# Writing attention's queries and keys once, and spreading them by GpSimd and DMA

## The chip, the cores and the metric

One core of one Trainium2 chip. The metric is the device time of one execution in microseconds (us), as the median of the runs; lower is better. The kernel before takes 546.99 us (median of three runs, 546.97 to 547.77).

## The reference

The input x is 32 sequences of 64 channels by 512 positions. The kernel computes two residual blocks, all in float32.

```python
# 1: windowed cross attention; 8 heads of 8 channels, window 16, padded 8 left and 7 right
x = x + tanh(g_xattn) * xattn(layernorm(x), ctx)
#    q = Wq @ layernorm(x) + bq;   k = Wk @ ctx + bk;   v = Wv @ ctx + bv
#    per head and position t: softmax over the 16 keys at t-8 .. t+7, then the mean of v, then Wo, bo
# 2: four streams of 128 features, mixed by a doubly stochastic 4x4 matrix per token
x = x + tanh(g_ffn) * ffn(layernorm(x))
#    logits = rmsnorm(x) @ W;  H_res = 50 Sinkhorn iterations;  H_pre, H_post = softmax
#    out = H_res mixed streams + H_post * ((H_pre mixed streams) @ W_branch)
```

## The kernel before

**Stages.** The 32 sequences are taken as 16 pairs; a pair's channels (2 x 64) fill the 128 partitions. The attention stage (0 to about 365 us) runs one pair after another. After it come the Sinkhorn iterations on VectorE and ScalarE (to about 516 us), and the mixing of the streams and the stores. The change touches the attention stage, and at the end of the kernel only where two small tiles lie.

**A pair.** Its 512 positions are cut into 16 blocks of 32, and four blocks make a group, so a pair has groups 0 to 3. A group's scores are eight matmuls (two records each in the trace for one 4-byte product): the stationary operand is a block of `q_bd`, 128 channels by 4 x 32 columns, the moving one a part of `k_bd`, 128 channels by 4 x 48 columns. Heads are kept apart by zeros. `q_bd[:, block, u, :]` holds queries only in the partitions 32u to 32u+31 and zero elsewhere; `k_bd[:, v, :]` holds keys only in the partitions of the heads with index v modulo 4. So one product gives the scores of all 8 heads and both sequences.

**Pipeline.** Each engine runs its own program over steps (pairs) and groups, and the programs meet in semaphores. In the step of pair s and group g TensorE computes the scores of group n, and the values of group n-2; VectorE the maxima and the subtraction of n, then the transposition of the probabilities of n-1; ScalarE the exponential of n, the copies `o_t` out of the values of n-2 and the mask for n+2; GpSimd scales `o_t` of n-3. Between the groups stands work for other pairs: the query product of the next pair s+1 behind group 0 (L511, into `a_ps`), its key product behind group 1 (L518, into `b_ps`), its value product behind group 2 (L526), and layer norm, logits and branch product of the pairs s-1 to s-3. `T` in this text is the start of the first scores of a pair.

**Queries and keys before.** ScalarE writes them from PSUM straight into the spread tiles. Behind group 0 it copies the queries in four instructions of 32 partitions each (L933) into `q_bd`, which has been zeroed once. Ahead of group 2 it writes the keys in four instructions over 128 partitions (L864), each with the mask of one v as its scale and a masked bias (`bk_head`). TensorE waits for both (`q_ev`, `k_ev`) ahead of group 0 of the pair (L420, L421), and the instructions behind that wait on its queue wait too.

**SP's queue.** SP issues all DMAs, in the order of its program: in step s the loads of x and ctx of pair s+2, the second load of x for s (`x_res`), the store of `xn2` of s-2, then, when the transposed values of s+1 are ready, four DMAs that spread them from `v_t` into `v_bd` (L389).

**GpSimd.** In a step: a small copy and the scaling of one group and the bias on `x_res` in g 0 (L1044), one scaling of `o_t` in each group (L1037), and in g 3 the normalisation of the input of pair s+2 (L328), whose output the next query product reads.

Of the kernel before, what the change touches and what calls it, by code (L numbers as in the profile page):

```python
# [29 lines left out]
ALU = mybir.AluOpType  # L30
# [3 lines left out]
P = 128  # L34
B, C, T = 32, 64, 512
HEADS, WINDOW = 8, 16
HD = C // HEADS
# [30 lines left out]

K_ID, K_MASK, K_TOK, K_HEAD = 0, P, P + KW, 2 * P + KW
NCONST = K_HEAD + V  # L70
NPICK = NS * P + 2 * (NS - 1)
# [55 lines left out]
def build(nc, x, ctxin, small, consts, pick_rows, w4, wl, wb, out, xn_dram):  # L127
    with ExitStack() as ctx:
# [19 lines left out]
        ident = consts_sb[:, K_ID:K_ID + P]  # L148
        head_mask = consts_sb[:, K_HEAD:K_HEAD + V]
# [3 lines left out]
        bk_head = sb("bk_head", [P, V])  # L153
        x_in = [sb(f"x_in{b}", [P, T]) for b in range(2)]
        ctx_in = [sb(f"ctx_in{b}", [P, T]) for b in range(2)]
        x_res = [sb(f"x_res{b}", [P, T]) for b in range(2)]
        xn = [sb(f"xn{b}", [P, T]) for b in range(2)]
        v_sb = [sb(f"v_sb{b}", [P, TP]) for b in range(2)]
        q_bd = [sb(f"q_bd{b}", [P, NTB, U, TB]) for b in range(2)]
        k_bd = [sb(f"k_bd{b}", [P, V, TP]) for b in range(2)]  # L160
# [21 lines left out]
        logit = sb("logit", [P, PAIRS, NLOG])  # L182
        hbd = [sb(f"hbd{b}", [P, QT, TB, NS]) for b in range(2)]
        gbd = [sb(f"gbd{b}", [P, QT, TB, NS]) for b in range(2)]
        h_tok = sb("h_tok", [P, PAIRS, NS, NS])
# [18 lines left out]

        NZERO = 13

# [5 lines left out]
        x_ld, c_ld, r_ld = sem2("x_ld"), sem2("c_ld"), sem2("r_ld")  # L212
        vx, xn_st = sem2("vx"), sem2("xn_st")
        st1_raw, st1, ln1_a, y1, nw1, xn_rdy = (sem(s) for s in ("st1_raw", "st1", "ln1_a", "y1", "nw1", "xn_rdy"))
# [125 lines left out]
        with nc.Block() as block:  # L340

            @block.sync
            def _(sp):
# [17 lines left out]
                def pair(s):  # L361
                    s2, s1, m1, m2 = s.at(2), s.at(1), s.at(-1), s.at(-2)

                    if s2.exists() and s.exists():
                        sp.wait_ge(xn_rdy, s.p + 1)
                        load_x(s2)
                        sp.wait_ge(v_mm, s.p + 1)
                        settle(sp)
                        load_ctx(s2)

                    if s.exists():
                        if m2.exists():
                            sp.wait_ge(x2_rdy, m2.p + 1)
                            settle(sp)
                        sp.dma_start(x_res[s.b][:], pick(x_pair, s)).then_inc(r_ld[s.b], 16)
                    if m2.exists():
                        sp.wait_ge(xn2_rdy, m2.p + 1)
                        sp.dma_start(pick(xn_pair, m2), xn2[m2.b][:]).then_inc(xn_st[m2.b], 16)
                    if s1.exists():
                        sp.wait_ge(vt, s1.p + 1)  # L380
                        settle(sp)
                        last = Group(s1.at(-2), NG - 1)
                        if s1.fixed and s1.p == 0:
                            sp.wait_ge(cleared, 3)
# [25 lines left out]
            def _(pe):  # L410
                pe.wait_ge(w_ld, 16)

                def scores(n):
# [5 lines left out]
                    if n.g == 0:  # L419
                        pe.wait_ge(q_ev, s.p + 1)  # L420
                        pe.wait_ge(k_ev, s.p + 1)  # L421

# [164 lines left out]
            def _(v):  # L587

                for t in k_bd:
                    v.memset(t[:, :, 0:PAD], 0.0).then_inc(zeroed, 1)  # L590
                    v.memset(t[:, :, PAD + T:TP], 0.0).then_inc(zeroed, 1)
                for t in v_sb:
# [7 lines left out]
                def clear():  # L600
# [15 lines left out]
                                    ALU.mult).then_inc(gain_rdy, 1)  # L616
                    v.tensor_tensor(bk_head[:], head_mask, small_sb[:, C_BK:C_BK + 1].broadcast_to([P, V]),
                                    ALU.mult).then_inc(gain_rdy, 1)
                    v.wait_ge(gain_rdy, 3)
                    v.wait_ge(zeroed, NZERO)  # L620
                    for t in (v_bd[0], q_bd[1], v_bd[1]):
                        v.memset(t[:], 0.0).then_inc(cleared, 1)
# [221 lines left out]
            def _(a):  # L844
# [6 lines left out]
                def pair(s):  # L851
                    s2, s1, m2, m3 = s.at(2), s.at(1), s.at(-2), s.at(-3)
                    for g in range(NG):
# [4 lines left out]
                        if g == 2 and s1.exists():  # L858
                            a.wait_ge(k_mm, s1.p + 1)
                            if s1.fixed and s1.p == 0:  # L860
                                a.wait_ge(gain_rdy, 3)
                                a.wait_ge(const_ld, 16)
                            for h in range(V):
                                ins = a.activation(k_bd[s1.b][:, h, PAD:PAD + T], b_ps[:], ACT.Identity,  # L864
                                                   scale=head_mask[:, h:h + 1], bias=bk_head[:, h:h + 1])
                            ins.then_inc(k_ev, 1)
                        if g == 3 and s1.exists():
# [56 lines left out]
                        if g == 0 and s1.exists():  # L924
                            a.wait_ge(q_mm, s1.p + 1)
                            if s1.fixed and s1.p < 2:

                                a.wait_ge(cleared if s1.p else zeroed, 3 if s1.p else NZERO)
# [90 lines left out]
            def _(pool):  # L1019
                pool.memset(q_bd[0][:], 0.0).then_inc(zeroed, 1)  # L1020

                def pair(s):
                    s2, m1, m2 = s.at(2), s.at(-1), s.at(-2)
                    for g in range(NG):
                        n = Group(s, g)
                        if g == 0 and m2.exists():
                            pool.wait_ge(st2, m2.p + 1)
                            settle(pool)
                            pool.tensor_copy(row(mv_all, m2), mv2[m2.b][:]).then_inc(mvc, 1)
                        if g == 3 and s2.exists() and not (s2.fixed and s2.p == 0):  # L1030
                            normalise_input(pool, s2)
# [7 lines left out]
                        if g == 0 and m1.exists():  # L1039
                            if m1.fixed and m1.p == 0:  # L1040
                                pool.wait_ge(gain_rdy, 3)
                            pool.wait_ge(r_ld[m1.b], m1.uses * 16)
# [105 lines left out]
```

## Time and profile before

| | |
|---|---|
| median of the runs | 546.99 us |
| span of the profiled execution | 543.9 us (its own time stands in no view; the median is 3.1 us above the span) |
| TensorE (PE) busy | 381.3 us (70%) |
| VectorE (DVE) busy | 448.6 us (82%) |
| ScalarE (ACT) busy | 408.8 us (75%) |
| GpSimd (POOL) busy | 139.9 us (26%) |
| HBM read and written | 17.59 MB and 8.39 MB |

The page and every view come from one execution. Busy shares are averages over stages with different limits: over the whole span VectorE is the fullest engine, since the Sinkhorn stage keeps it at nine tenths or more for some 135 us, in which TensorE is nearly idle. What the change is worth has to be read from the attention stage alone. In all rows times are us from the start of the span unless marked ns.

### The profile page before, as it was taken

To read this page: it belongs to the slowest core of one execution; us is meant where nothing else is said; L and a number is where in the kernel's file an instruction comes from. 1 tells how busy PE (TensorE), PEld (TensorE's weight loads), DVE (VectorE), ACT (ScalarE), POOL (GpSimd) and SP (SyncE) were. 2 spreads that over 40 slices of the span, in tenths; PEclk is the share of its full clock that TensorE was granted. 3 is DMA by queue.
4 is the path that set the end of the run, shared out by engine and by line. 5 is a ranking of instruction groups with operands and counts; after the bars stand their busy time and mean duration, and the time that the engine had idled before them with its cause. 6 is when DMAs were issued, how large, how long until landed. Compare 5 with 4: busy or idle time off the path is not lost.

```text
span 543.9 us, 9288 instructions
## 1 busy us (share of the span) xinstructions
PE 381.3 (70%) x2308; PEld 331.2 (61%) x2308; DVE 448.6 (82%) x1108; ACT 408.8 (75%) x1319; POOL 139.9 (26%) x197
## 2 busy tenths in 40 slices
PE   3788889999999999999999998765203333200376
PEld 1576778878878878878878888655202222200376
DVE  5588888798798798798797788359999999999966
ACT  5589889989989989989989985336786666759900
POOL 1231422332322322322322302200203333340033
PEclk9699999999999999999999999865555555555599
DMA  4202320311321311311311201046000000000018
GB/s 137 79 18 63 99 71 30 100 51 49 99 58 40 98 56 42 98 46 52 98 43 56 62 21 40 19 145 185 0 1 1 1 0 0 0 0 1 1 58 253
DMA packets 23737, 30.87 MB, mean 57 GB/s; under 512 B 2720, under 2 KB 11168, under 8 KB 23712
## 3 DMA queue, kind: packets, MB, share of 16 engines
q1 hardware_dynamic: 23712, 30.59, 18.7%
q8 instruction: 10, 0.16, 0.1%
q14 instruction: 15, 0.12, 0.1%
HBM read 17.59 MB, written 8.39 MB: 48 GB/s over the span
## 4 chain that ended last, share of the span: by engine, by line
PE 32%; ACT 28%; DVE 26%; issue 12%; POOL 1%; ACTq 0%; DMA 0%; DVEq 0%; SPq 0%; POOLq 0%
PE o_ps L449 14%; DVE m L785 11%; ACT o_t L913 6%; DVE sums L779 6%; PE s_ps L435 5%; ACT prob L895 4%; ACT lns L978 4%; PE o_ps L470 4%; ACT k_bd L864 4%; ACT q_bd L933 3%; PE s_ps L565 3%; DVE negmax L640 2%; ACT recs L983 2%; ACT s_ps L921 2%; PE a_ps L479 2%
## 5 line engine op out<-in xcount | busy, mean ns | idle before, releaser
L449 PE MATMUL o_ps<-v_bd,prob_t 128*128 128x132 f32 x1024 | 131.9, 280 | 23.4 <-ACT o_t L913 22.1
L449 PEld LDWEIGHTS o_ps<-v_bd,prob_t 128*128 128x128 f32 x1024 | 123.0, 190 | 33.7 <-issue 27.7
L435 PEld LDWEIGHTS s_ps<-k_bd,q_bd 128*128 128x128 f32 x512 | 87.4, 193 | 23.1 <-issue 23.1
L640 DVE TENSOR_REDUCE negmax<-s_ps 128x16 f32<-128x768 f32 x64 | 60.7, 949 | 45.4 <-PE s_ps L435 45.0
L435 PE MATMUL s_ps<-k_bd,q_bd 128*128 128x192 f32 x512 | 96.0, 331 | 0.0
L785 DVE TENSOR_TENSOR m<-m,recs 128x80 f32<-128x80 f32 (+1 forms) x294 | 87.0, 323 | 5.3 <-ACT recs L983 4.9
L978 ACT ACTIVATE lns<-sums 128x20 f32<-128x20 f32 (+1 forms) x294 | 59.3, 219 | 32.4 <-DVE sums L779 25.0
L659 DVE STREAM_TRANSPOSE prob_t<-prob 128x1024 f32<-128x1024 f32 x64 | 76.0, 1188 | 0.0
L554 PE MATMUL s_ps<-z_all,gbd 128*128 (+1 forms) x112 | 26.8, 420 | 66.9 <-ACT z_all L998 56.1
L895 ACT ACTIVATE prob<-prob 128x768 f32<-128x768 f32 x64 | 54.3, 848 | 22.0 <-DVE prob L645 21.9
L913 ACT COPY o_t<-o_ps 32x128 f32<-32x128 f32 x256 | 65.5, 256 | 2.2
L554 PEld LDWEIGHTS s_ps<-z_all,gbd 128*128 128x128 f32 x112 | 23.6, 314 | 70.0 <-issue 59.0
L645 DVE TENSOR_TENSOR prob<-s_ps,negmax 128x768 f32<-128x768 f32 x64 | 61.3, 957 | 2.7
L983 ACT ACTIVATE recs<-lns 128x20 f32<-128x20 f32 (+1 forms) x294 | 55.3, 215 | 3.1
L1037 POOL TENSOR_TENSOR o_t<-o_t,rden 128x128 f32<-128x128 f32 x64 | 26.0, 406 | 98.9 <-DVE rden L653 95.6
L921 ACT COPY s_ps<-consts_sb 128x768 f32<-128x768 f32 x62 | 48.9, 789 | 0.0
L933 ACT ACTIVATE q_bd<-a_ps,small_sb 32x512 f32<-32x512 f32 x64 | 43.4, 678 | 5.4 <-PE a_ps L511 4.5
L864 ACT ACTIVATE k_bd<-b_ps,bk_head,consts_sb 128x512 f32<-128x512 f32 x64 | 44.6, 783 | 0.1
L779 DVE TENSOR_REDUCE sums<-m 128x20 f32<-128x80 f32 x147 | 39.0, 293 | 1.7
L470 PEld LDWEIGHTS o_ps<-wl_sb,xr_t 128*128 128x128 f32 x128 | 31.1, 327 | 4.9 <-ACT xr_t L885 3.1
L470 PE MATMUL o_ps<-wl_sb,xr_t 128*128 128x24 f32 x128 | 30.8, 379 | 3.6 <-ACT xr_t L885 2.3
L776 DVE TENSOR_REDUCE sums<-m 128x20 f32<-128x80 f32 x150 | 31.1, 236 | 1.7
(130 smaller groups left out, 533.1 us busy)
## 6 DMA issues: line engine op xcount, KB each, us to landing
v_bd<-v_t SPq DMA_DIRECT2D x64, 70.1 KB, 2.0
x_in<-x SPq DMA_DIRECT2D x16, 256.0 KB, 2.8
ctx_in<-ctx SPq DMA_DIRECT2D x16, 256.0 KB, 2.8
x_res<-x SPq DMA_DIRECT2D x16, 256.0 KB, 3.2
xn_scratch<-xn SPq DMA_DIRECT2D x16, 256.0 KB, 2.0
out<-z_all SPq DMA_DIRECT2D x16, 256.0 KB, 2.8
pick_sb<-pick SPq DMA_DIRECT2D x1, 259.0 KB, 3.5
w_sb<-w SPq DMA_DIRECT2D x1, 256.0 KB, 3.2
```

The source lines that it names most:

```text
L435: mm = pe.matmul(s_ps[n.b][:, h, e * V * KW:(e + 1) * V * KW], q_bd[s.b][:, tb].rearrange("p u t -> p (u t)"), k_bd[s.b][:, :, t0:t0 + KW] ...
L449: mm = pe.matmul(o_ps[:, e, 0:U * VW], prob_t[n.b][:, k, e, :], v_bd[s.b][:, :, n.g * GT + e + k, :], start=(k == 0), stop=(k == 1))
L470: mm = pe.matmul(l_ps, xr_t[m.b][:, j:QT * P:NS], wl_sb[:, j, :], start=(j == 0), stop=(j == NS - 1))
L640: v.tensor_reduce(negmax[n.b][:].rearrange("p (h a) -> p h a", h=2), scores, AX.X, ALU.max, negate=True).then_inc(mx, 1)
L659: v.transpose(prob_t[m.b][:].rearrange("p k e (a t) -> p k (e a) t", t=TB), prob[m.b][:].rearrange("p a (k s) -> p k a s", k=2)).then_inc( ...
L779: v.tensor_reduce(sums[:, streams[k]], cols(m4, streams[k]), AX.X, ALU.add).then_inc(red[k], 1)
L785: v.tensor_tensor(m4[:, g], m4[:, g], over(recs, g), ALU.mult).then_inc(mul[k], 1)
L864: ins = a.activation(k_bd[s1.b][:, h, PAD:PAD + T], b_ps[:], ACT.Identity, scale=head_mask[:, h:h + 1], bias=bk_head[:, h:h + 1])
L895: a.activation(prob[n.b][:, :, 0:KW], prob[n.b][:, :, 0:KW], ACT.Exp, scale=SCALE).then_inc(ex, 1)
L913: ins = a.copy(dst.rearrange("p (e u) d -> p e u d", u=U), o_all[r, :, :, h * HD:(h + 1) * HD])
L978: a.activation(lns[:, g], sums[:, g], ACT.Ln, scale=1.0 / LIFT).then_inc(lnd[k], 1)
L983: a.activation(recs[:, g], lns[:, g], ACT.Exp, scale=-1.0).then_inc(rec[k], 1)
```

## The change

Queries and keys are written once, plain, into new tiles `q_sb` and `k_sb` of 128x512 each, by one ScalarE instruction each with the ordinary bias. SP then copies the keys of each of the 16 heads and sequences (8 partitions by 2 KB) into its place in `k_bd`, and TensorE waits for these DMAs. GpSimd multiplies the queries by the mask of each 32-partition group and writes all four parts of `q_bd`, zeros included. SP's new DMAs stand ahead of those of `v_bd`; GpSimd's multiplies stand at g 1 of a step, ahead of the scaling of that group. `k_bd` is now zeroed whole at the start and `q_bd` no longer. `hbd` and `gbd`, of the later stages, move into `q_bd[0]`.

```diff
+        q_sb = [sb(f"q_sb{b}", [P, T]) for b in range(2)]
+        k_sb = [sb(f"k_sb{b}", [P, T]) for b in range(2)]
...
-        hbd = [sb(f"hbd{b}", [P, QT, TB, NS]) for b in range(2)]
-        gbd = [sb(f"gbd{b}", [P, QT, TB, NS]) for b in range(2)]
+        hbd, gbd = ([q_bd[0][:, 4 * (2 * k + b):4 * (2 * k + b) + 4].rearrange("p t u r -> p t (u r)")
+                    .rearrange("p t (a i) -> p t a i", a=TB) for b in range(2)] for k in range(2))
...
@@ sync, in the step of pair s, ahead of the DMAs of v_bd @@
+                    if s1.exists():
+                        sp.wait_ge(k_ev, s1.p + 1)
+                        settle(sp)
+                        if s1.at(-2).exists():
+                            sp.wait_ge(sc, s1.at(-1).p * NG)
+                        else:
+                            sp.wait_ge(zeroed, NZERO)
+                        settle(sp)
+                        for h in range(U * V):
+                            r = slice(HD * h, HD * h + HD)
+                            sp.dma_start(k_bd[s1.b][r, h % V, PAD:PAD + T], k_sb[s1.b][r, :]).then_inc(kx[s1.b], 16)
...
@@ tensor, ahead of group 0 @@
-                        pe.wait_ge(q_ev, s.p + 1)
-                        pe.wait_ge(k_ev, s.p + 1)
+                        pe.wait_ge(q_spread, s.p + 1)
+                        pe.wait_ge(kx[s.b], s.uses * 16 * U * V)
...
@@ vector, at the start @@
-                for t in k_bd:
-                    v.memset(t[:, :, 0:PAD], 0.0).then_inc(zeroed, 1)
-                    v.memset(t[:, :, PAD + T:TP], 0.0).then_inc(zeroed, 1)
+                v.memset(k_bd[0][:], 0.0).then_inc(zeroed, 1)
...
-                    v.tensor_tensor(bk_head[:], head_mask, small_sb[:, C_BK:C_BK + 1].broadcast_to([P, V]),
-                                    ALU.mult).then_inc(gain_rdy, 1)
...
-                    for t in (v_bd[0], q_bd[1], v_bd[1]):
+                    for t in (v_bd[0], v_bd[1]):
                         v.memset(t[:], 0.0).then_inc(cleared, 1)
...
@@ scalar, g 2 @@
-                            for h in range(V):
-                                ins = a.activation(k_bd[s1.b][:, h, PAD:PAD + T], b_ps[:], ACT.Identity,
-                                                   scale=head_mask[:, h:h + 1], bias=bk_head[:, h:h + 1])
-                            ins.then_inc(k_ev, 1)
+                            if s1.at(-2).exists():
+                                a.wait_ge(kx[s1.b], (s1.uses - 1) * 16 * U * V)
+                            a.activation(k_sb[s1.b][:], b_ps[:], ACT.Identity,
+                                         bias=small_sb[:, C_BK:C_BK + 1]).then_inc(k_ev, 1)
...
@@ scalar, g 0 @@
                             if s1.at(-2).exists():
-                                a.wait_ge(sc, s1.at(-1).p * NG)
-                            for u in range(U):
-                                r = slice(TB * u, TB * u + TB)
-                                ins = a.activation(q_bd[s1.b][r, :, u, :],
-                                                   a_ps[r, :].rearrange("p (a t) -> p a t", t=TB),
-                                                   ACT.Identity, bias=small_sb[r, C_BQ:C_BQ + 1])
-                            ins.then_inc(q_ev, 1)
+                                a.wait_ge(q_spread, s1.p - 1)
+                            a.activation(q_sb[s1.b][:], a_ps[:], ACT.Identity,
+                                         bias=small_sb[:, C_BQ:C_BQ + 1]).then_inc(q_ev, 1)
...
@@ gpsimd @@
-                pool.memset(q_bd[0][:], 0.0).then_inc(zeroed, 1)
+                pool.memset(k_bd[1][:], 0.0).then_inc(zeroed, 1)
+
+                def spread_queries(s):
+                    pool.wait_ge(q_ev, s.p + 1)
+                    settle(pool)
+                    if s.fixed and s.p == 0:
+                        pool.wait_ge(const_ld, 16)
+                    if s.at(-2).exists():
+                        pool.wait_ge(sc, s.at(-1).p * NG)
+                    settle(pool)
+                    for u in range(U):
+                        ins = pool.tensor_scalar(q_bd[s.b][:, :, u, :], q_sb[s.b][:].rearrange("p (a t) -> p a t", t=TB),
+                                                 group_mask[:, u:u + 1], 1.0, ALU.mult, ALU.mult)
+                    ins.then_inc(q_spread, 1)
...
+                        if g == 1 and s1.exists():
+                            spread_queries(s1)
```

`settle` increments a semaphore that nobody waits for.

## Rows read from the trace of the kernel before

**Rows 1.** The page: the span in 40 equal slices, tenths of a slice.

```profile
PE   3788889999999999999999998765203333200376
...
PEclk9699999999999999999999999865555555555599
DMA  4202320311321311311311201046000000000018
```

**Rows 2.** Busy us of each engine (and instructions), then granted clock, DMA share, GB/s.

```profile
186.00:229.00 43.00, 41.09 (x263) 35.67 (x262) 36.11 (x59) 38.68 (x97) 12.34 (x21) 1.00 0.20 62
```

**Rows 3.** Waits from 100 to 340 us: who waited for whom, us, times, longest.

```profile
DVE negmax L640 <- PE s_ps L435: 29.1, 25, 2.3
...
PE o_ps L449 <- ACT o_t L913: 11.3, 22, 0.9
```

**Rows 4.** Timeline of PE over one pair: start, us, instruction, idle before it.

```profile
217.72 1.46 PE L435 MATMUL s_ps<-k_bd,q_bd 128*128 128x192 f32 x8
...
219.86 2.08 PE L449 MATMUL o_ps<-v_bd,prob_t 128*128 128x132 f32 x16 [0.67 <-ACT o_t L913]
...
225.67 2.06 PE L449 MATMUL o_ps<-v_bd,prob_t 128*128 128x132 f32 x16
...
238.22 1.46 PE L435 MATMUL s_ps<-k_bd,q_bd 128*128 128x192 f32 x8
```

**Rows 5.** Timeline of ACT in that pair, and v_sb's group in the view by line.

```profile
224.01 2.75 ACT L933 ACTIVATE q_bd<-a_ps,small_sb 32x512 f32<-32x512 f32 x4
...
230.39 2.79 ACT L864 ACTIVATE k_bd<-b_ps,bk_head,consts_sb 128x512 f32<-128x512 f32 x4
...
L871 ACT ACTIVATE v_sb<-a_ps,small_sb 128x512 f32<-128x512 f32 x4 | 2.7, 687 | 0.1
```

**Rows 6.** Timeline of SP's DMA queue, one DVE row, and v_bd's time to landing.

```profile
3.07 0.43 SPq L345 DMA_DIRECT2D x_in<-x  x1
3.54 0.43 SPq L348 DMA_DIRECT2D ctx_in<-ctx  x1
...
218.29 0.70 DVE L681 STREAM_TRANSPOSE v_t<-v_sb 128x544 f32<-128x544 f32 x1
...
219.16 2.42 SPq L389 DMA_DIRECT2D v_bd<-v_t  x4
...
228.94 0.36 SPq L378 DMA_DIRECT2D xn_scratch<-xn  x1
...
DMA to landing us min/median/max: 1.9/2.0/3.3
```

**Rows 7.** Clock in a stretch of the drain (columns as Rows 2), and PE there.

```profile
341.27 3.33 PE L449 MATMUL o_ps<-v_bd,prob_t 128*128 128x132 f32 x16 [2.03 <-ACT o_t L913]
...
342.00:343.00 1.00, 1.00 (x6) 1.00 (x6) 0.90 (x2) 0.00 (x0) 0.00 (x0) 0.50 0.00 0
...
345.00:346.00 1.00, 0.09 (x1) 0.12 (x2) 0.10 (x1) 0.95 (x4) 0.67 (x2) 0.88 0.00 0
```

**Rows 8.** POOL's two kinds of tensor_scalar, and DVE's transposition o_c.

```profile
L328 POOL TENSOR_SCALAR xn<-x_in,mv,ln 128x512 f32<-128x512 f32 x4 | 8.3, 2083 | 0.8 <-POOL ln L325 0.8
...
225.07 1.57 POOL L1044 TENSOR_SCALAR x_res<-x_res,gains 128x512 f32<-128x512 f32 x1
...
235.03 0.71 DVE L636 STREAM_TRANSPOSE o_c<-o_t 128x512 f32<-128x512 f32 x1
```

**Rows 9.** Timeline of PE: first key product, first scores of pairs 0, 2 and 15.

```profile
9.43 1.68 PE L518 MATMUL b_ps<-ctx_in,w_sb 128*128 128x512 f32 x2
...
15.66 1.48 PE L435 MATMUL s_ps<-k_bd,q_bd 128*128 128x192 f32 x4
...
54.44 1.46 PE L435 MATMUL s_ps<-k_bd,q_bd 128*128 128x192 f32 x8
...
320.12 1.46 PE L435 MATMUL s_ps<-k_bd,q_bd 128*128 128x192 f32 x8
```

More of the change, by code:

```diff
@@ L67 @@
 NSMALL = C_BASE + NLOG
-K_ID, K_MASK, K_TOK, K_HEAD = 0, P, P + KW, 2 * P + KW
-NCONST = K_HEAD + V
+K_ID, K_MASK, K_TOK, K_GROUP = 0, P, P + KW, 2 * P + KW
+NCONST = K_GROUP + U
 NPICK = NS * P + 2 * (NS - 1)
@@ L148, in build @@
         ident = consts_sb[:, K_ID:K_ID + P]
-        head_mask = consts_sb[:, K_HEAD:K_HEAD + V]
+        group_mask = consts_sb[:, K_GROUP:K_GROUP + U]
         ident_bf = sb("ident_bf", [P, P], BF16)
@@ L152, in build @@
         gains = sb("gains", [P, 8])
-        bk_head = sb("bk_head", [P, V])
         x_in = [sb(f"x_in{b}", [P, T]) for b in range(2)]
@@ L203, in build @@
         m_ps = [s_ps[0][:, 0, :], s_ps[1][:, 0, :], s_ps[0][:, 1, :], s_ps[1][:, 1, :]]
-        NZERO = 13
+        NZERO = 10
         small_ld, w_ld, const_ld, wf_ld = (sem(s) for s in ("small_ld", "w_ld", "const_ld", "wf_ld"))
@@ L212, in build @@
         x_ld, c_ld, r_ld = sem2("x_ld"), sem2("c_ld"), sem2("r_ld")
-        vx, xn_st = sem2("vx"), sem2("xn_st")
+        kx, vx, xn_st = sem2("kx"), sem2("vx"), sem2("xn_st")
+        q_spread = sem("q_spread")
         st1_raw, st1, ln1_a, y1, nw1, xn_rdy = (sem(s) for s in ("st1_raw", "st1", "ln1_a", "y1", "nw1", "xn_rdy"))
@@ L383, in pair @@
                         if s1.fixed and s1.p == 0:
-                            sp.wait_ge(cleared, 3)
+                            sp.wait_ge(cleared, 2)
                         if last.exists():
@@ L616, in clear @@
                                     ALU.mult).then_inc(gain_rdy, 1)
-                    v.tensor_tensor(bk_head[:], head_mask, small_sb[:, C_BK:C_BK + 1].broadcast_to([P, V]),
-                                    ALU.mult).then_inc(gain_rdy, 1)
-                    v.wait_ge(gain_rdy, 3)
+                    v.wait_ge(gain_rdy, 2)
                     v.wait_ge(zeroed, NZERO)
-                    for t in (v_bd[0], q_bd[1], v_bd[1]):
+                    for t in (v_bd[0], v_bd[1]):
                         v.memset(t[:], 0.0).then_inc(cleared, 1)
@@ L859, in pair @@
                             a.wait_ge(k_mm, s1.p + 1)
-                            if s1.fixed and s1.p == 0:
-                                a.wait_ge(gain_rdy, 3)
-                                a.wait_ge(const_ld, 16)
-                            for h in range(V):
-                                ins = a.activation(k_bd[s1.b][:, h, PAD:PAD + T], b_ps[:], ACT.Identity,
-                                                   scale=head_mask[:, h:h + 1], bias=bk_head[:, h:h + 1])
-                            ins.then_inc(k_ev, 1)
+                            if s1.at(-2).exists():
+                                a.wait_ge(kx[s1.b], (s1.uses - 1) * 16 * U * V)
+                            a.activation(k_sb[s1.b][:], b_ps[:], ACT.Identity,
+                                         bias=small_sb[:, C_BK:C_BK + 1]).then_inc(k_ev, 1)
                         if g == 3 and s1.exists():
@@ L925, in pair @@
                             a.wait_ge(q_mm, s1.p + 1)
-                            if s1.fixed and s1.p < 2:
-                                a.wait_ge(cleared if s1.p else zeroed, 3 if s1.p else NZERO)
                             if s1.at(-2).exists():
-                                a.wait_ge(sc, s1.at(-1).p * NG)
-                            for u in range(U):
-                                r = slice(TB * u, TB * u + TB)
-                                ins = a.activation(q_bd[s1.b][r, :, u, :],
-                                                   a_ps[r, :].rearrange("p (a t) -> p a t", t=TB),
-                                                   ACT.Identity, bias=small_sb[r, C_BQ:C_BQ + 1])
-                            ins.then_inc(q_ev, 1)
+                                a.wait_ge(q_spread, s1.p - 1)
+                            a.activation(q_sb[s1.b][:], a_ps[:], ACT.Identity,
+                                         bias=small_sb[:, C_BQ:C_BQ + 1]).then_inc(q_ev, 1)
                         if g == 0 and m2.exists():
@@ L1019, in _ @@
             def _(pool):
-                pool.memset(q_bd[0][:], 0.0).then_inc(zeroed, 1)
+                pool.memset(k_bd[1][:], 0.0).then_inc(zeroed, 1)
[11 more added lines that the diff above has]
+                    ins.then_inc(q_spread, 1)
                 def pair(s):
-                    s2, m1, m2 = s.at(2), s.at(-1), s.at(-2)
+                    s2, s1, m1, m2 = s.at(2), s.at(1), s.at(-1), s.at(-2)
                     for g in range(NG):
@@ L1040, in pair @@
                             if m1.fixed and m1.p == 0:
-                                pool.wait_ge(gain_rdy, 3)
+                                pool.wait_ge(gain_rdy, 2)
                             pool.wait_ge(r_ld[m1.b], m1.uses * 16)
@@ L1116 @@
         consts[p, K_MASK + t:K_MASK + t + WINDOW] = 0.0
-        consts[p, K_HEAD + (p // HD) % V] = 1.0
+        consts[p, K_GROUP + p // TB] = 1.0
         consts[p, K_TOK + (p // NS) * NS:K_TOK + (p // NS) * NS + NS] = 1.0
```

## The prediction

> **What bounds the kernel now.** I read the page first: engine totals and the slices of the span. TensorE (PE) is busy 9 tenths or more from the seventh slice to the twenty-fourth, at full clock [rows 1]: that is the attention stage. ScalarE looks just as full, so the next view is the busy time in a stretch of two pairs in its middle [rows 2]: PE works 41.09 us of 43.00, ScalarE (ACT) 38.68, VectorE (DVE) 36.11, GpSimd (POOL) 12.34. Then the waits: PE loses 11.3 us in 22 waits, over nearly twelve pairs, for o_t, which ACT copies out of PSUM; most of DVE's own idle time is PE's scores [rows 3]. So PE bounds the stage, with just under 1 us of slack a pair. Last I read the timeline of one pair, and call T the start of its first scores: 217.72, and 238.22 for the next, a period of 20.5 us [rows 4]. In it PE stands once, for 0.67 us, ahead of the values at 219.86 [rows 4]. That wait comes from a chain through the copy of xr_t, not from the query or key copies.
>
> So the 8 key and query instructions that ACT sheds are worth little by themselves, and what decides is whether keys and queries still arrive before PE asks for them.
>
> **The change, part by part.**
>
> *ScalarE.* Four query copies take 2.75 us and four key copies 2.79 us [rows 5]; one plain copy with a bias costs 0.69 us, as v_sb's does [rows 5]. ACT sheds 2.75 + 2.79 - 2 x 0.69 = 4.2 us a pair. PE was the bound, so this frees at most PE's slack, 0.9 us a pair, and 0.2 of it surely, a small second wait of the odd group. I cost it at nothing as long as something later than ACT sets the period.
>
> *Keys: 16 DMAs in SP's queue.* This is the decisive part. In the kernel before, the keys are ready when ACT's fourth copy ends, and PE asks for them at 238.22. The first copy starts at 230.39 [rows 5], so a single one would end at 231.08: the DMAs have 238.22 - 231.08 = 7.1 us. They need: the hand-overs ACT to SP and DMA to PE, 0.3 us together (SP issues its first DMA of v_bd 0.17 us after the transposition it waits for ended at 218.99) [rows 6]; 15 steps from the first issue to the last; and a landing, 2.0 us in the median for v_bd [rows 6]. The step has no row of its own. The nearest two: four DMAs of v_bd, inside SBUF like the new ones, take 2.42 us, 0.61 each [rows 6]; loads with rows of 2 KB like the new ones follow each other at 3.07 and 3.54, 0.47 each [rows 6]. The new ones share the place with one and the row size with the other, so I take the middle, 0.54, with both ends for the range. The transfer takes 0.3 + 15 x 0.54 + 2.0 = 10.4 us (9.35 to 11.45) and has 7.1. Keys come 3.3 us late, and PE, in order, holds everything behind that wait: scores, values, and through them the next key product.
>
> That makes a loop. From T to ACT's key copy the kernel before takes 230.39 - 217.72 = 12.67 us. PE's 0.67 us wait is in it and goes, since after a long stall o_t is ready; one copy of 0.69 is added: 12.7. The path in it is PE's scores, values, query product, scores, logits and values, then ACT's o_t, mask and z_all copies; nothing that ACT sheds lies on it, because at that point ACT waits for the values that end at 225.67 + 2.06 = 227.73 [rows 4]. The period becomes 12.7 + 10.4 = 23.1 us (22.05 to 24.15), against 20.5.
>
> *The clock.* PE has then finished its pair by T + 19.8 and stands still for more than 3 us. In the trace, after PE had stood for 2.03 us ahead of the values at 341.27, the granted clock was 0.50 of full speed, 1.2 instead of 2.4 GHz, in the microsecond from 342, and back at 0.88 in that from 345; those values took 3.33 us instead of 2.06 [rows 7]. A stall at least as long, in every pair, should do the same: 1.3 us more on PE, and PE's first 9 us after T are on the loop. The period is 24.4 us. If the clock holds, it is 23.1.
>
> *Other work in SP's queue.* Behind the 16 DMAs stand v_bd's four and the next loads. v_bd's first issue moves from T + 22.0 behind the last key issue, near T + 21; its values are asked for two groups into the next pair, so nothing waits. Ahead of them stands the store of xn2, issued at 228.94, T + 11.2 [rows 6], before the keys are ready at T + 12.7. Neither counts. The 256 KB that the keys move are small beside a DMA share that is mostly 1 to 3 tenths [rows 1].
>
> *Queries: four masked multiplies on POOL.* A tensor_scalar over 128x512 with one operation takes 1.57 us (x_res), with two 2.08 us (xn, the mean of four) [rows 8]; the new ones have two, so I take 2.08, 8.3 us for four. POOL reaches them after x_res, at 226.64, T + 8.9 [rows 8], and is done at T + 17.2, ahead of PE's need at T + 19.8 and far ahead of the keys at T + 23.1. Queued behind them are two of POOL's scalings of o_t, 0.4 us each, which DVE wants for its transposition o_c at 235.03, T + 17.3 [rows 8]; they end near T + 18.0. DVE waits 0.7 us there, which the key stall covers; without that cover it would cost up to 0.7 us a pair. The next input is normalised on POOL only after ACT's g 3 step, later still.
>
> *Memsets, constants, shared buffers.* One larger memset on DVE and one on POOL at the start, one less later on; they lie beside the first loads, 0. hbd and gbd lie in a tile that is idle by then, 0.
>
> *The first pairs.* The key product of pair 0 ends at 11.11 [rows 9]; with the copy the keys leave ACT at 11.9 and land at 11.9 + 10.4 = 22.3, where scores started at 15.66 [rows 9]. The next two intervals lack the logits and the branch product of a finished pair, some 2 us: 10.7 + 10.4 = 21.1 for the first, in whose first microseconds PE was at low clock before too, and with 1.3 us for the clock 22.4 for the second. So pair 2 starts at 22.3 + 21.1 + 22.4 = 65.8, against 54.44 [rows 9].
>
> *Sum.* Pair 15 starts at 65.8 + 13 x 24.4 = 383.0 instead of 320.12 [rows 9], 62.9 us later. What follows it, the drain and the Sinkhorn and mixing stages, issues the same instructions. The page's span is 543.9 us and the median of the runs 546.99, 3.1 us more, which I keep: 546.99 + 62.9 = 610.
>
> **The rivals.**
>
> *Keys late, clock holds.* Speaks for it: waits of about 1 us leave the clock at 1.0 in the steady stage [rows 2]. Against it: the stall is three times that. 22.3 + 2 x 21.1 + 13 x 23.1 = 364.8, plus 44.7 us: 592.
>
> *Keys hidden, so faster.* Place: the same 7.1 us between the key copy and PE's scores. If the step is 0.32 us or less, 0.3 + 15 x 0.32 + 2.0 fits, and ACT's relief is all that is left: between 0.2 and 0.9 us a pair over 14 pairs, 3 to 13 us, less what POOL's 0.7 us takes back; I put it at 541. For it: PE's slack is there [rows 3]. Against it: no issue rows come that close together, 0.47 is the least I take from the trace [rows 6]. The Trainium skill, DMA: Bandwidth & Descriptors, section Issuing engines are not separate DMA queues, says that the sequencer's time to start a DMA is usually small relative to the DMA itself. By that rule the transfer would be little more than one landing and the result this rival; the row of v_bd, 0.61 us an issue beside 2.0 us to land, times 16, is why I give it little.
>
> *GpSimd sets the pace.* It overtakes the keys only if a masked multiply takes over 3.8 us, for instance because its output is strided; its nearest row is a little over half of that [rows 8]. At 4.2 us each the queries come at T + 25.7, with the clock a period of 27: near 645.
>
> *Issues dearer in a burst of 16 than in one of 4.* At 0.7 us a step the period is 26.8, pair 15 starts near 419: 645 again.
>
> **How the numbers follow.** Keys late with the clock falling 0.62; keys late, clock holding 0.20; keys hidden 0.05 (of it 0.01 no change); GpSimd 0.04; dearer bursts 0.09. Forecast 610. Lower end: step 0.47 and clock held, 21.25 + 2 x 20.05 + 13 x 22.05 = 348.0, 575. Upper end: step 0.61 with the low clock, 23.35 + 22.15 + 23.45 + 13 x 25.45 = 399.8, 627, and up to 632 if the low clock lasts somewhat longer than in its row. Some 0.18 lies outside. Within 0.2% is about what a measurement can tell from no change: faster 0.04, same 0.01, slower 0.95.
>
> **What would show it.** Between key copy and first scores of each pair some 10 us, filled by 16 issues; PE's largest wait a DMA's, named k_bd, 3 us or more a pair; the start of pairs 24 us apart; granted clock under 1.0 behind each stall; ACT near 14 us busy a pair; POOL near 15, its multiplies 2.1 us, done before the keys. I would be wrong if the issues were under 0.35 us apart, if a single key DMA took much longer to land than v_bd's, or if PE's wait named GpSimd.

## The result, and the profile after

The changed kernel takes 652.36 us (median of 4 runs, 651.53 to 654.35) against 547.38 for the kernel before beside it: a ratio of 1.1918, with an interval of 1.1886 to 1.195. It is 105 us slower. The forecast was slower too, but 610 us with a range of 575 to 632: the time lies 20 us above the range. The mechanism of the forecast is in the trace; two terms of its sum were too small.

The page of the changed kernel, parts of it, as in [rows 1], and the group of GpSimd's new multiplies:

```profile
span 652.6 us, 9597 instructions
...
PE 414.9 (64%) x2308; PEld 364.5 (56%) x2308; DVE 450.5 (69%) x1103; ACT 344.7 (53%) x1223; POOL 185.1 (28%) x261
...
PE   3549578696886968869687696876852123310086
...
PEclk9588797897978979789797897979555555555589
...
L1030 POOL TENSOR_SCALAR q_bd<-q_sb,consts_sb 128x512 f32<-128x512 f32 x64 | 45.3, 727 | 24.0 <-ACT q_sb L934 24.0
```

The attention stage now fills 29 slices of a longer span. Where TensorE (PE) had a row of nines it alternates, and so does its clock. ScalarE (ACT) is busy 344.7 us instead of 408.8: the change does what it says, 64 us of ScalarE are gone. PE issues as many matmuls as before and is busy 34 us longer.

The waits from 100 to 400 us, as in [rows 3] (who waited for whom, us, times, longest):

```profile
POOL mv_all L1041 <- DVE mv L705: 123.9, 11, 11.6
ACT prob L901 <- DVE prob L654: 119.1, 33, 8.3
DVE negmax L649 <- PE s_ps L448: 101.5, 24, 7.8
...
PE s_ps L448 <- DMA k_bd<-k_sb: 54.4, 10, 5.7
```

The last of these rows is the one that matters: PE waits for the key DMAs, 5.4 us a pair, and DVE in turn for PE's scores. The rows of ACT and POOL are waits for DVE. No row has PE waiting for GpSimd (POOL), or for o_t for long.

One pair of the steady stage in the timeline, all engines, answering to [rows 4 to 6] and [rows 8]:

```profile
209.42 2.92 PE L448 MATMUL s_ps<-k_bd,q_bd 128*128 128x192 f32 x8 [5.44 <-DMA k_bd<-k_sb]
...
212.13 2.91 PE L462 MATMUL o_ps<-v_bd,prob_t 128*128 128x132 f32 x16
...
218.12 1.57 POOL L1058 TENSOR_SCALAR x_res<-x_res,gains 128x512 f32<-128x512 f32 x1
...
219.67 2.85 POOL L1030 TENSOR_SCALAR q_bd<-q_sb,consts_sb 128x512 f32<-128x512 f32 x4
...
223.42 0.69 ACT L871 ACTIVATE k_sb<-b_ps,small_sb 128x512 f32<-128x512 f32 x1
...
224.51 10.73 SPq L391 DMA_DIRECT2D k_bd<-k_sb  x16
...
235.44 2.43 SPq L402 DMA_DIRECT2D v_bd<-v_t  x4
236.71 2.92 PE L448 MATMUL s_ps<-k_bd,q_bd 128*128 128x192 f32 x8 [5.45 <-DMA k_bd<-k_sb]
```

The period is 236.71 - 209.42 = 27.3 us, against 20.5 before [rows 4]. It has two legs. From PE's first scores to the end of ACT's key copy: 224.11 - 209.42 = 14.7 us. From there through 16 issues and the last landing to PE's next scores: 236.71 - 224.11 = 12.6 us, of which 10.73 are issues. The last of the 16 issues starts near 234.6 (235.24 less 0.625), so its keys land about 2.1 us later, as v_bd's do [rows 6]. The scores behind the stall take 2.92 us instead of 1.46. The queries are ready at 222.52, 8.7 us before PE comes to its wait and 14 us before it uses them.

The view of the stretch (columns as [rows 2]) and the view of the line of the key DMAs:

```profile
209.42:236.71 27.29, 21.79 (x124) 19.26 (x125) 17.55 (x27) 14.38 (x38) 9.00 (x14) 0.88 0.21 58
208.00:209.00 1.00, 0.00 (x0) 0.00 (x0) 0.00 (x0) 0.00 (x0) 0.00 (x0) 0.50 0.09 18
209.00:210.00 1.00, 0.58 (x2) 0.59 (x3) 0.00 (x0) 0.00 (x0) 0.00 (x0) 0.50 0.46 106
214.00:215.00 1.00, 1.00 (x10) 1.00 (x10) 1.00 (x3) 0.64 (x1) 0.00 (x0) 0.98 0.00 0
215.00:216.00 1.00, 1.00 (x5) 0.52 (x4) 1.00 (x2) 0.95 (x5) 0.00 (x0) 1.00 0.00 0
...
L391 SPq DMA_DIRECT2D k_bd<-k_sb x256: 624/625/850, 12.1 to 425.4; - x128
```

The granted clock is already 0.50 in the microsecond from 208, before PE resumes at 209.42, and it is back in that from 214, some 4.6 us behind PE's first scores. An issue takes 625 ns, with the gap behind it 10.93 / 16 = 0.68 us (from 224.51 to v_bd's first at 235.44).

### The profile page after: what moved, and what is told of

Its sections match the earlier page's. It is cut to its first block, busy times and chain, and to the rows that moved or that the text cites. A ratio compares the mean times of both kernels' runs of the same rounds, so it can differ in the third digit from the quotient of the medians.

```text
span 652.6 us, 9597 instructions
## 1 busy us (share of the span) xinstructions
PE 414.9 (64%) x2308; PEld 364.5 (56%) x2308; DVE 450.5 (69%) x1103; ACT 344.7 (53%) x1223; POOL 185.1 (28%) x261
## 4 chain that ended last, share of the span: by engine, by line
PE 39%; DVE 18%; SPq 16%; ACT 12%; issue 10%; DMA 4%; ACTq 0%; DVEq 0%
SPq L391 16%; PE o_ps L462 14%; PE s_ps L448 12%; DVE m L794 9%; DVE sums L788 5%; PE o_ps L483 4%; ACT lns L977 4%; DMA k_bd<-k_sb 3%; PE a_ps L524 2%; PE s_ps L578 2%; ACT o_t L919 2%; ACT recs L982 2%; ACT k_sb L871 1%; ACT z_all L866 1%; PE a_ps L492 1%
## 5 line engine op out<-in xcount | busy, mean ns | idle before, releaser
L448 PE MATMUL s_ps<-k_bd,q_bd 128*128 128x192 f32 x512 | 117.1, 380 | 85.3 <-DMA k_bd<-k_sb 54.4
L448 PEld LDWEIGHTS s_ps<-k_bd,q_bd 128*128 128x128 f32 x512 | 102.8, 225 | 113.2 <-issue 112.9
L462 PE MATMUL o_ps<-v_bd,prob_t 128*128 128x132 f32 x1024 | 144.3, 297 | 6.5 <-ACT o_t L919 4.7
L462 PEld LDWEIGHTS o_ps<-v_bd,prob_t 128*128 128x128 f32 x1024 | 140.1, 210 | 12.2 <-issue 11.0
L567 PE MATMUL s_ps<-z_all,q_bd 128*128 (+1 forms) x128 | 30.3, 420 | 106.7 <-ACT z_all L997 55.8
L567 PEld LDWEIGHTS s_ps<-z_all,q_bd 128*128 128x128 f32 x128 | 26.9, 315 | 110.1 <-issue 99.2
L1030 POOL TENSOR_SCALAR q_bd<-q_sb,consts_sb 128x512 f32<-128x512 f32 x64 | 45.3, 727 | 24.0 <-ACT q_sb L934 24.0
L1041 POOL COPY mv_all<-mv 128x2 f32 (+1 forms) x16 | 3.0, 184 | 172.8 <-DVE mv L705 172.8
L927 ACT COPY s_ps<-consts_sb 128x768 f32<-128x768 f32 x62 | 48.9, 789 | 0.0
```

What stands on the lines that cost most here:

```text
L448: mm = pe.matmul(s_ps[n.b][:, h, e * V * KW:(e + 1) * V * KW], q_bd[s.b][:, tb].rearrange("p u t -> p (u t)"), k_bd[s.b][:, :, t0:t0 + KW] ...
L462: mm = pe.matmul(o_ps[:, e, 0:U * VW], prob_t[n.b][:, k, e, :], v_bd[s.b][:, :, n.g * GT + e + k, :], start=(k == 0), stop=(k == 1))
```

## The experiments

**Each half alone.** First the keys by DMA, with the queries written by ScalarE as before:

```diff
 # the changed kernel, with:
-                                a.wait_ge(q_spread, s1.p - 1)
-                            a.activation(q_sb[s1.b][:], a_ps[:], ACT.Identity,
-                                         bias=small_sb[:, C_BQ:C_BQ + 1]).then_inc(q_ev, 1)
+                                a.wait_ge(sc, s1.at(-1).p * NG)
+                            for u in range(U):
+                                r = slice(TB * u, TB * u + TB)
+                                ins = a.activation(q_bd[s1.b][r, :, u, :],
+                                                   a_ps[r, :].rearrange("p (a t) -> p a t", t=TB),
+                                                   ACT.Identity, bias=small_sb[r, C_BQ:C_BQ + 1])
+                            ins.then_inc(q_ev, 1)
...
-                        if g == 1 and s1.exists():
-                            spread_queries(s1)
...
```

> Queries are written by ScalarE as in the kernel before (four copies, no GpSimd multiplies); keys still go by 16 DMAs. Theory: the key transfer alone makes the loop (ScalarE's key copy, 16 issues, landing, TensorE's first scores), so the time stays at 652 us within 3, and the pairs stay 27.3 us apart. Rival: GpSimd's multiplies are part of the cost (the scaling of o_t queued behind them, a path to SBUF shared with VectorE); then this kernel is more than 5 us faster than the changed one.

It took 659.26 us (one run). The whole loss is here, and a little more: GpSimd's multiplies are no part of the cost, so the rival is out, but the time missed the expected 652 by 7 us. The timeline shows the same 5.4 us stall and a period of 269.53 - 242.05 = 27.5 us:

```profile
242.05 2.92 PE L448 MATMUL s_ps<-k_bd,q_bd 128*128 128x192 f32 x8 [5.45 <-DMA k_bd<-k_sb]
...
269.53 2.92 PE L448 MATMUL s_ps<-k_bd,q_bd 128*128 128x192 f32 x8 [5.44 <-DMA k_bd<-k_sb]
```

Pair 2 starts at 77.20 instead of 74.23, and pair 15 at 433.58 instead of 427.49: of the 7 us, 3.0 lie in the first pairs and 3.1 in the 13 periods after them. What makes these longer is not shown.

Then the queries by GpSimd, with the keys written by ScalarE as before:

```diff
 # the kernel before, with:
+                            a.activation(q_sb[s1.b][:], a_ps[:], ACT.Identity,
+                                         bias=small_sb[:, C_BQ:C_BQ + 1]).then_inc(q_ev, 1)
...
-                        pe.wait_ge(q_ev, s.p + 1)
+                        pe.wait_ge(q_spread, s.p + 1)
...
+                        if g == 1 and s1.exists():
+                            spread_queries(s1)
...
```

> The other half alone: ScalarE writes queries once and GpSimd spreads them, keys are written by ScalarE's four masked copies as before. Theory: four multiplies of 0.73 us end far ahead of TensorE's need, so no loss; ScalarE sheds 2 us a pair of which little is on TensorE's path: 543 to 548 us. Rival as above: clearly slower than the kernel before, 552 us or more.

541.96 us, ratio 0.9908 (0.9876 to 0.9941): this half is a gain of 1%, and its median is 1 us below the expected range. Its steady period is still 20.5 us; the larger part of the gain lies in the start, where pair 2 begins at 51.21 instead of 54.44.

**Fewer key DMAs.** Three kernels issue 8, 12 and 10 of the 16.

```diff
-                        for h in range(U * V):
+                        for h in range(8):
...
-                        pe.wait_ge(kx[s.b], s.uses * 16 * U * V)
+                        pe.wait_ge(kx[s.b], s.uses * 16 * 8)
...
```

> Leaves out part of the computation: only the first 8 of 16 key DMAs of a pair are issued, the keys of the second sequence of each pair stay zero. Theory: each issue is worth 0.68 us of transfer, 8 fewer take 12.6 us down to 7.2, which is what TensorE leaves between the key copy and its scores in the kernel before (7.1): the stall and the low clock behind it go, 541 to 552 us. Rival, the landing is what is slow (a single small DMA lands late, whatever stands ahead of it): at least 600 us.

545.56 us, ratio 0.996 (0.9942 to 0.9978). With 8 issues less, the whole loss of 105 us is gone: what is slow is the row of issues, not the landing of one small DMA.

> Leaves out the last 4 of the 16 key DMAs of a pair. By the changed kernel's own timeline the transfer is 12.6 us and an issue 0.68: 4 fewer give 9.9, a stall of 2.7 us instead of 5.45. Theory, low clock follows the stall: 24.6 us a pair, 1.7 of it for the clock, 610 us within 6. Rival, a stall of under 3 us leaves the clock alone: 22.9 a pair, 585 us within 6.

> Leaves out the last 6 of the 16 key DMAs of a pair. The transfer is 8.5 us, the stall 1.4. Theory: a stall of this size leaves the clock at 2.4 GHz, as waits of 1 us did before the change: 13.0 + 8.5 = 21.5 us a pair, 562 us within 5. Rival: the clock falls here too, 23.2 a pair, 588 us within 5.

Twelve took 603.59 us and ten 572.07 (one run each). Twelve is 0.4 us under the range that was expected if the low clock follows the stall (604 to 616), and far from the other. PE in two pairs of it, with the DMA issues between them, and in two of the kernel with ten:

```profile
232.74 1.99 PE L448 MATMUL s_ps<-k_bd,q_bd 128*128 128x192 f32 x8 [2.77 <-ACT s_ps L927]
234.53 3.25 PE L462 MATMUL o_ps<-v_bd,prob_t 128*128 128x132 f32 x16
...
247.09 8.07 SPq L391 DMA_DIRECT2D k_bd<-k_sb  x12
...
256.63 1.99 PE L448 MATMUL s_ps<-k_bd,q_bd 128*128 128x192 f32 x8 [2.63 <-ACT s_ps L927]
```

```profile
234.31 1.56 PE L448 MATMUL s_ps<-k_bd,q_bd 128*128 128x192 f32 x8 [1.29 <-DMA k_bd<-k_sb]
235.71 1.98 PE L462 MATMUL o_ps<-v_bd,prob_t 128*128 128x132 f32 x16
...
241.98 3.40 PE L462 MATMUL o_ps<-v_bd,prob_t 128*128 128x132 f32 x16
...
257.30 1.56 PE L448 MATMUL s_ps<-k_bd,q_bd 128*128 128x192 f32 x8 [1.17 <-DMA k_bd<-k_sb]
...
264.88 2.06 PE L462 MATMUL o_ps<-v_bd,prob_t 128*128 128x132 f32 x16
```

With twelve the stall is 2.7 us, each steady pair has values of about 3.25 us that lie for the most part at the low clock, and the period is 23.9. (The view puts the wait down to a ScalarE copy, L927, but that one writes the mask of a later group; the last of the 12 issues starts at 254.5, and with 2.0 us to land its keys are there at 256.6.) The step from one issue to the next is (8.07 - 0.625) / 11 = 0.68 us, with 16 of them (10.73 - 0.625) / 15 = 0.67: a longer row of issues does not make each one dearer. With ten the stall is 1.3 us and the low clock comes in every second pair, eight microseconds after the stall: the values take 3.40 us in one pair and 2.06 in the next, and the pairs stand 23.0 and 21.4 us apart in turn. So neither theory of the last run holds alone: the prices of both nearly occur, in turn (21.5 and 23.2 us were expected), and 572 lies between 562 and 588.

**Does the low clock cost what it seems?** PE gets something to do while it waits:

```diff
+WARM = 24
...
+                    warm = n.g == 0 and s.at(-1).exists()
+                    if warm:
+                        pe.wait_ge(mk, n.n - 1)
+                        for k in range(WARM):
+                            pe.matmul(s_ps[n.b][:, 0, 400:496], w4_sb[:, 3, :], w4_sb[:, 2, 0:96], start=True, stop=True,
+                                      skip_group_check=True)
                     if n.g == 0:
                         pe.wait_ge(q_spread, s.p + 1)
                         pe.wait_ge(kx[s.b], s.uses * 16 * U * V)
...
```

> The changed kernel, with 24 products that nobody reads (96 columns each, into columns of the score bank that no score uses) on TensorE between the end of a pair and its wait for the keys; they replace idling and should fill 5.3 of the 5.45 us stall. Theory: the clock then stays at 2.4 GHz, the first scores of a pair take 1.46 us and its first values 1.98 instead of 2.92 and 2.9, so that each of 15 intervals shrinks by 2 us or a little more: 618 to 626 us, pairs 25.2 us apart. Rival: the low clock lies beside other waits on the loop and only the transfer counts: 645 us or more.

638.01 us, ratio 1.1643 (1.1604 to 1.1683): between the two forecasts, and in neither. The added products write into the bank of the scores, so only the time is meant here; the other instructions are the same. Two of its pairs in the view of stretches, with one microsecond of the first, then values of the first and the second pair in the timeline:

```profile
176.70:203.70 27.00, 26.64 (x172) 23.64 (x173) 17.57 (x27) 14.46 (x38) 9.02 (x14) 0.94 0.20 60
229.10:254.60 25.50, 25.13 (x172) 22.56 (x172) 17.58 (x27) 14.47 (x38) 9.02 (x14) 1.00 0.22 63
...
187.00:188.00 1.00, 1.00 (x4) 0.48 (x4) 0.96 (x2) 0.48 (x4) 1.00 (x3) 0.50 0.00 0
```

```profile
184.40 2.93 PE L469 MATMUL o_ps<-v_bd,prob_t 128*128 128x132 f32 x16
...
229.14 1.57 PE L455 MATMUL s_ps<-k_bd,q_bd 128*128 128x192 f32 x8
...
241.49 0.69 ACT L878 ACTIVATE k_sb<-b_ps,small_sb 128x512 f32<-128x512 f32 x1
...
254.66 1.54 PE L455 MATMUL s_ps<-k_bd,q_bd 128*128 128x192 f32 x8
```

Where the clock stays up, the period is 25.5 us: 242.18 - 229.14 = 13.0 to the end of the key copy and 12.5 for the transfer. The same leg took 14.7 in the changed kernel, so the low clock costs 1.7 us a pair there, and this was shown by taking it away. But of the 13 intervals from pair 2 to pair 15 only five are like that, 24.0 to 25.5 us long. In the other eight, 26.9 to 27.2 us long, the clock falls about 8 us behind the first scores: in the one shown its mean is 0.94 although PE is busy 26.64 of 27.00 us (with the added products), and values in the middle take 2.93 us. The clock fell there without an idle stretch ahead of it. Why, no run here settles.

**What makes an issue dear?** Two kernels keep 16 DMAs and change what each moves: 16 partitions instead of 8, and half of each row.

```diff
 # the changed kernel, with:
-                            r = slice(HD * h, HD * h + HD)
+                            r = slice(2 * HD * (h // 2), 2 * HD * (h // 2) + 2 * HD)
```

> Copies 16 partitions in each of the 16 key DMAs instead of 8 (two heads together), so wrong keys stand beside the right ones; only its time is meant. Theory: an issue in SP's queue costs 0.625 us whatever the partitions, so the time stays at 652 us within 4. Rival: 8 partitions leave half of the 16 DMA engines unused and that makes an issue dearer; then the issues fall to v_bd's 0.58 us or less, pairs come at least 0.7 us closer together, 642 us or less.

```diff
-                            sp.dma_start(k_bd[s1.b][r, h % V, PAD:PAD + T], k_sb[s1.b][r, :]).then_inc(kx[s1.b], 16)
+                            sp.dma_start(k_bd[s1.b][r, h % V, PAD:PAD + T // 2], k_sb[s1.b][r, 0:T // 2]).then_inc(kx[s1.b], 16)
```

> Copies only the first 256 of 512 positions of the keys (1 KB a row instead of 2 KB), the rest stays zero. Theory: bytes do not count, neither in the issue nor in the landing: 652 us within 4. Rival: the landing of 16 DMAs in a row is bound by what they move; then the transfer shortens by 1 us or more and the time falls below 640.

Half the bytes: 654.37 us, issues of 625 ns, and the first scores of each pair within 0.3 us of where they were (236.71 and 427.49 in both traces). For the issues bytes don't count; PE's stall is 5.28 us instead of 5.45, so the landing may be 0.2 us shorter, and the pairs come no closer. Twice the partitions: 652.00 us, the number that the theory gave, for another reason. The line of its DMAs, a pair, and the clock in it:

```profile
L391 SPq DMA_DIRECT2D k_bd<-k_sb x256: 512/589/742, 12.3 to 420.4; - x128
...
231.79 2.92 PE L448 MATMUL s_ps<-k_bd,q_bd 128*128 128x192 f32 x8 [4.75 <-DMA k_bd<-k_sb]
234.50 3.58 PE L462 MATMUL o_ps<-v_bd,prob_t 128*128 128x132 f32 x16
...
247.41 10.02 SPq L391 DMA_DIRECT2D k_bd<-k_sb  x16
...
257.62 2.42 SPq L402 DMA_DIRECT2D v_bd<-v_t  x4
...
259.03 2.92 PE L448 MATMUL s_ps<-k_bd,q_bd 128*128 128x192 f32 x8 [4.73 <-DMA k_bd<-k_sb]
...
237.00:238.00 1.00, 1.00 (x7) 1.00 (x7) 1.00 (x2) 0.67 (x1) 0.00 (x0) 0.61 0.00 0
```

An issue of 16 partitions takes 589 ns, one of 8 partitions 625. So the theory's premise, 0.625 us whatever the partitions, is wrong. The step is now (10.02 - 0.589) / 15 = 0.63 us. That is close to v_bd's, whose issues take 0.59 us each: (2.42 - 0.59) / 3 = 0.61 with 32 partitions. So most of what sets the new DMAs apart from v_bd's is that they have only 8 partitions. The Trainium skill, DMA: Bandwidth & Descriptors, section Why a DMA increments its semaphore by 16 and not by 1, says that a DMA issued this way uses the largest number of engines, up to 16, that divides its outermost dimension, and that the issuing sequencer itself writes what is then missing of the increment of 16. The 36 ns between 8 and 16 partitions would fit that, but no run here shows the write itself or what it costs. The 16 issues take 10.02 us instead of 10.73 and the stall is 0.7 us shorter. Yet the steady pairs stay 27.2 to 27.3 us apart: the values behind the stall take 3.58 us instead of 2.91. The clock is still low for most of the microsecond from 237, until some 6.0 us behind the first scores at 231.79, where it was 4.6 in the changed kernel. PE resumed earlier, the low clock did not end earlier, and the gain went into slow matmuls.

**Two queues.** Eight of the DMAs move behind ScalarE's key copy:

```diff
-                        for h in range(U * V):
+                        for h in range(8):
...
+                            a.wait_ge(k_ev, s1.p + 1)
+                            if s1.at(-2).exists():
+                                a.wait_ge(sc, s1.at(-1).p * NG)
+                            else:
+                                a.wait_ge(zeroed, NZERO)
+                            for h in range(8, U * V):
+                                r = slice(HD * h, HD * h + HD)
+                                a.dma_start(k_bd[s1.b][r, h % V, PAD:PAD + T], k_sb[s1.b][r, :]).then_inc(kx[s1.b], 16)
```

> The same 16 key DMAs, 8 issued by SP and 8 by ScalarE right behind its key copy. Theory: what is long is the row of issues, not the moving of the data; two queues side by side take 0.4 + 7 x 0.68 + 2.0 = 7.2 us, about what TensorE leaves (7.1), so the stall and the low clock go; ScalarE pays 8 x 0.6 = 5 us a pair for it, more than the 4.2 it shed, ahead of its exponential of group 2: 548 to 565 us. Rival: both queues share what generates the transfers, the 16 issues take as long as in one queue: 640 us or more.

630.49 us, ratio 1.1506 (1.1433 to 1.1579): neither. The timeline:

```profile
234.52 5.70 ACTq L880 DMA_DIRECT2D k_bd<-k_sb  x8
234.65 5.95 SPq L391 DMA_DIRECT2D k_bd<-k_sb  x8
...
240.34 0.84 ACT L909 ACTIVATE prob<-prob 128x768 f32<-128x768 f32 x1 [5.93 <-issue]
...
242.34 3.48 PE L462 MATMUL o_ps<-v_bd,prob_t 128*128 128x132 f32 x16 [4.20 <-ACT o_t L927]
```

The transfer is as short as the theory had it: two queues issue side by side, 5.95 / 8 = 0.74 us an issue on SP and 5.70 / 8 = 0.71 on ACT against 10.73 / 16 = 0.67 on SP alone, and PE's wait for keys is gone. What the theory left out is what stands behind ACT's 5.7 us of issues: the exponential of group 2 and the o_t copy. PE now waits 4.2 us for these, and the values behind that wait are at the low clock, 3.48 us instead of 2.06. The stall has moved, not gone.

**A version that beats both.** GpSimd spreads the keys as well, with four masked multiplies in its g 3; SP's key DMAs go.

```diff
-                        for h in range(U * V):
-                            r = slice(HD * h, HD * h + HD)
-                            sp.dma_start(k_bd[s1.b][r, h % V, PAD:PAD + T], k_sb[s1.b][r, :]).then_inc(kx[s1.b], 16)
...
-                        pe.wait_ge(kx[s.b], s.uses * 16 * U * V)
+                        pe.wait_ge(k_spread, s.p + 1)
...
+                def spread_keys(s):
+                    pool.wait_ge(k_ev, s.p + 1)
...
+                    for h in range(V):
+                        ins = pool.tensor_scalar(k_bd[s.b][:, h, PAD:PAD + T], k_sb[s.b][:],
+                                                 head_mask[:, h:h + 1], 1.0, ALU.mult, ALU.mult)
+                    ins.then_inc(k_spread, 1)
...
+                        if g == 3 and s1.exists():
+                            spread_keys(s1)
...
```

> No key DMAs: GpSimd spreads the keys too, by four masked multiplies of 128x512 in its g 3. Theory: 4 x 0.73 = 2.9 us for a transfer that had 7.1 us, so no stall, and ScalarE keeps its relief of 4.2 us a pair. TensorE's slack is 0.9 us a pair, of which 0.2 surely goes: 534 to 545 us, faster than both kernels. Rival: GpSimd's longer queue delays the normalised input or the scaling of o_t, and the time is 548 us or more.

537.48 us, ratio 0.9841 (0.981 to 0.9872), 1.6% faster than the kernel before. In its timeline:

```profile
209.86 1.46 PE L439 MATMUL s_ps<-k_bd,q_bd 128*128 128x192 f32 x8
...
211.99 2.08 PE L453 MATMUL o_ps<-v_bd,prob_t 128*128 128x132 f32 x16 [0.67 <-ACT o_t L910]
...
222.47 0.69 ACT L862 ACTIVATE k_sb<-b_ps,small_sb 128x512 f32<-128x512 f32 x1
...
225.60 2.69 POOL L1031 TENSOR_SCALAR k_bd<-k_sb,consts_sb 128x512 f32<-128x512 f32 x4
...
230.13 1.46 PE L439 MATMUL s_ps<-k_bd,q_bd 128*128 128x192 f32 x8
```

The keys are spread at 228.29, 1.8 us before PE wants them. The period is 20.3 us, 0.2 less than before; that the relief of a second small wait gives this is not shown. The 0.67 us wait for o_t is where it was. The larger part of the gain lies at the start: pair 2 begins at 49.63 instead of 54.44, pair 15 at 311.36 instead of 320.12.

## Why the prediction was wrong

**What held.** TensorE bounds the stage with under 1 us of slack, so ScalarE's relief is worth little: all of it, without the key DMAs, brings 0.2 to 0.3 us a pair in the steady stage (the version above). The key transfer became a loop through ACT's key copy, SP's queue and PE's scores; the halves taken apart and the kernel with 8 DMAs show it. The low clock goes with the stall; in the changed kernel it begins 2.2 us before PE resumes, with 12 DMAs about 1 us after PE has resumed. In the steady stage of the kernel before and of the version that beats both, which have no such stall, the clock stays at 1.00; but it also fell in most pairs of the kernel whose stall was filled, so the stall is not its only condition. No wait of PE names anything else in SP's or GpSimd's queue.

**The step that failed: the term of one issue.** The prediction took 0.54 us for the step from one key DMA to the next, the middle between loads with 2 KB rows (0.47) and v_bd's DMAs (0.61), "since the new ones share the place with one and the row size with the other", and let the range end at 0.61. It measured 0.67 to 0.68. The row size, half of the reason for the middle, has no part in it: with half a row the issue is the same 625 ns. The step lies above v_bd's, not below it, and most of the distance is the number of partitions: 0.63 us with 16, close to v_bd's 0.61 with 32, and 0.67 with 8. With 15 steps, a hand-over of 0.4 us from ACT (224.11 to 224.51) and a landing of 2.1, the transfer came to 12.6 us instead of 10.4: 2.2 us a pair. The upper bound was wrong for the same reason: the nearest row, v_bd with 32 partitions, was taken as an end though the new shape lay outside both rows.

**The second term: the low clock.** Forecast 1.3 us a pair, from one stretch of the drain. The leg from scores to key copy took 14.7 us with it and 13.0 without (PE kept busy): 1.7. The other 0.3 of that leg is its estimate at full clock, 12.7.

Together 2.2 + 0.4 + 0.3 = 2.9 us in a steady period, 27.3 instead of 24.4. The 13 periods from pair 2 to pair 15 take 353.3 us, 27.2 in the mean, 36 us more than forecast. Pair 2 itself starts at 74.23 instead of 65.8, 8 us more, of which three longer transfers are 6.6. Pair 15 so starts at 427.49 us instead of 383.0, 44 us late; the profiled execution, 654.35 us, is 44 above the forecast, the median 42.

**GpSimd, forecast 2.08 us a multiply, measured 0.73.** It was mis-sized by a factor of nearly three, to the safe side, and hidden either way. What this hid is that the keys could have gone the same way: 4 x 2.08 would have been 8.3 us for a transfer that had 7.1. A multiply by a mask of one value a partition and by the constant 1.0 took 0.71 to 0.73 us, the normalisation with two operands per partition 2.08 and the bias with a single operation 1.57 [rows 8], though all are a tensor_scalar over 128x512; what in the form makes the difference, no run here separates. The Trainium skill, GPSIMD Engine Reference, section 3.1, gives 768 ns predicted and 769 measured for 512 elements as its best case; the multiplies here are somewhat faster, and the measurement decides.

**The rivals.** *Keys hidden* failed. 16 steps of 0.68 us stand beside a landing of 2.0. The rule of the Trainium skill that went with this rival, DMA: Bandwidth & Descriptors, section Issuing engines are not separate DMA queues, holds at best loosely for one such DMA (0.68 against 2.0 us) and not for sixteen in a row. *Clock holds* failed in the change; *GpSimd sets the pace* never came near. *Issues dearer in a burst*, given 0.09 and 0.7 us a step, came nearest, though not because of the burst: the step is the same with 12 issues as with 16, and v_bd's four keep their 0.61 behind them (2.43 us). Its time was added up too low: by the prediction's own terms, 24.7 + 23.5 + 24.8 + 13 x 26.8, pair 15 starts at 421.4 and the time is 648, not 645.

## What to carry to other kernels

A DMA in a chain of dependences costs its landing once and its issue every time: count the issues, multiply them by the step of the nearest shape in the trace, and compare with the time from the producer's end to the consumer's start, here 7.1 us. Moving work off a full engine pays only if what replaces it fits into that gap; the cheapest replacement was a compute engine with idle time, and one row of the right instruction form would have said so. When a row for a new shape is missing and it is smaller or odder than all rows at hand, the dearest row is not an upper bound.

## What was unexpected about the hardware

- The clock turns a stall into more than its length, and not in proportion. At stalls of 5.4 and 2.7 us every steady pair had a low stretch, at 1.3 us every second one, eight microseconds after the stall. At 5.4 us it began 2.2 us before PE resumed. A stall shortened by 0.7 us (16 partitions a DMA) gained nothing, because the low clock ended no earlier.
- With PE busy 26.64 of 27.00 us, added products included, the clock still fell, in eight of 13 intervals. What sets this off is open.
- SP and ACT issue DMAs nearly independently: 0.74 and 0.71 us an issue side by side, against 0.67 on SP alone. But ACT's own instructions stand still meanwhile, 5.7 us here.
- A DMA of 8 partitions costs more to issue than one of 16: 625 ns, with rows of 2 KB or 1 KB, against 589.
